# Long attention: the weighted sums of two key steps issued together at every second step

## The diff under test

At an odd step no sums are issued; at an even step the sums of the two steps before follow each other, and the shares of maxima stay where they were. A block has 25 steps (`KT`); the sums of its last step still follow the loop. The assertion holds the count odd, so that all others are covered in pairs.

```diff
@@ attend @@
         SPARE = 1
         PACE = 1 / 160
+        assert KT % 2 == 1
...
                             if part < 2:
                                 logits(g, 2 * kt + part)
-                            else:
+                            elif kt % 2 == 0:
+                                sums(g, kt - 2)
                                 sums(g, kt - 1)
                             for _ in range(share):
                                 maxima(ahead)
```

## The program it belongs to

```python
q, k, v = x @ Wq, x @ Wk, x @ Wv                 # x: 4 images, 3136 tokens, 128 channels
# split into 8 heads of 16 channels
sim  = jnp.einsum('bhid,bhjd->bhij', q, k) * SCALE
attn = jax.nn.softmax(sim, axis=-1)
out  = jnp.einsum('bhij,bhjd->bhid', attn, v)
```

## Baseline

| what | value |
|---|---|
| time, median of 3 runs | 1477.67 us (1476.41 to 1491.58) |
| the profiled execution | 1475.11 us, span 1473.3 us on its slowest core |
| long attention in the span | about 892 to 1352 us |
| TensorE (PE) busy, 1005 to 1050 us | 43.74 of 45 us |
| VectorE (DVE) busy, same stretch | 40.64 of 45 us |
| ScalarE (ACT) busy, same stretch | 29.63 of 45 us |
| granted TensorE clock, same stretch | 1.00 |
| `sums_ps` matmuls | 1600, eight for one step |
| maxima reductions | 686 |

### Its profile

How to read it: one execution, slowest core, us unless ns; L and a number is a source line. 1 busy time by engine, 2 the same in 40 slices (tenths; PEclk the granted TensorE clock), 3 DMA queues, 4 the chain that set the end, 5 groups by cost and what they waited for, 6 DMA issues and landing times. The chain is left out here.

```text
span 1473.3 us, 26503 instructions; the slowest of 8 cores (1464.4 to 1473.3 us)
## 1 busy us (share of the span) xinstructions
PE 1316.7 (89%) x10152; PEld 720.6 (49%) x10152; DVE 991.9 (67%) x2250; ACT 886.2 (60%) x1388; POOL 119.5 (8%) x133
## 2 busy tenths in 40 slices
PE   4699579999999999999978699999999999989999
PEld 2545247676766767667656213333333333323444
DVE  5677546666666666666647597898898888833664
ACT  3499647666666666666644205666667666686552
POOL 2544200000000000000024000000000000000000
PEclk9899889999999999999988658999999999998999
DMA  9477531111111111111106960000000000000000
GB/s 223 174 222 212 201 77 45 34 34 34 34 46 34 34 34 34 46 34 34 27 10 171 216 141 1 6 1 6 2 5 7 1 18 17 1 6 28 6 6 12
DMA packets 87494, 83.85 MB, mean 57 GB/s; under 512 B 56672, under 2 KB 83240, under 8 KB 85960
## 3 DMA queue, kind: packets, MB, share of 16 engines
q1 hardware_dynamic: 86360, 81.39, 21.0%
q10 hardware_dynamic: 1008, 0.77, 0.2%
HBM read 53.24 MB, written 28.90 MB: 56 GB/s over the span
## 5 line engine op out<-in xcount | busy, mean ns | idle before, releaser
L1537 DVE TENSOR_REDUCE maxima_of_parts<-max_ps 128x1 f32<-128x448 f32 x686 | 385.5, 618 | 48.9 <-PE max_ps L1422 41.9
L1560 ACT ACTIVATE weights<-s_ps 128x768 f32<-128x768 f32 (+1 forms) x400 | 309.1, 824 | 147.1 <-PE s_ps L1437 146.9
L1422 PE MATMUL max_ps<-k_stack,q_stack 96*128 96x448 bf16 (+1 forms) x728 | 240.7, 380 | 5.9 <-PEq L1050 5.5
L928 ACT ACTIVATE probs<-minus_logits,minus_max 128x784 f32<-128x784 f32 x196 | 184.5, 943 | 53.0 <-DVE minus_max L834 53.0
L1437 PE MATMUL s_ps<-q_stack,k_stack 99*128 99x384 bf16 (+1 forms) x800 | 199.0, 335 | 6.7 <-ACT weights L1560 6.1
L653 DVE COPY probs_turned<-turned_ps 128x512 f32<-128x512 f32 x196 | 115.5, 589 | 93.9 <-PE turned_ps L743 93.0
L1449 PE MATMUL sums_ps<-weights,values 128*32 128x384 f32 (+1 forms) x1600 | 175.7, 511 | 0.3 <-ACT weights L1560 0.3
L743 PE MATMUL turned_ps<-identity_w,probs 128*128 128x128 f32 x1176 | 160.2, 280 | 1.9 <-ACT probs L928 1.6
L743 PEld LDWEIGHTS turned_ps<-identity_w,probs 128*128 128x128 f32 x1176 | 136.1, 144 | 45.6 <-issue 35.9
L1422 PEld LDWEIGHTS max_ps<-k_stack,q_stack 96*128 96x128 bf16 (+1 forms) x728 | 66.9, 97 | 176.8 <-DVE maxima_of_parts L1537 133.5
L834 DVE CUSTOM_DVE_ANT_1 minus_logits<-logits_ps,bias_table 128x392 f32<-128x392 f32 x196 | 102.7, 561 | 58.6 <-PE logits_ps L721 58.4
(11 more groups left out here) (210 smaller groups left out, 1429.8 us busy)
## 6 DMA issues: line engine op xcount, KB each, us to landing
scratch_samples<-samples_sb SPq DMA_DIRECT2D x8, 2401.0 KB, 10.3
samp<-scratch_samples SPq DMA_DIRECT2D x49, 392.0 KB, 3.4
off_w_taps<-in_off_w_taps SPq DMA_DIRECT2D x14, 504.0 KB, 5.0
bias_table<-in_bias_table SPq DMA_DIRECT2D x1, 5408.0 KB, 41.8
k_stack<-scratch_k_parts SPq DMA_DIRECT2D x42, 112.0 KB, 4.6
patch<-in_patches SPq DMA_DIRECT2D x4, 882.0 KB
scratch_values<-values_ones SPq DMA_DIRECT2D x7, 448.0 KB, 5.7
values<-scratch_values SPq DMA_DIRECT2D x2, 1536.0 KB, 10.7
```

The lines of the kernel that those rows point to most:

```text
L928: act.activation(prob[:, n % 2, g], logit[:, g], ACT.Exp, bias=least[:, n % 2, g:g + 1], scale=-1.0, accum_out=den[:, n % END, g:g + 1]).t ...
L1422: last = pe.matmul(bank[size * place_of:size * place_of + size, 0:ROWT], qs[u][0:KD, j, first:first + size], ks[u][0:KD, j, keys], start=T ...
L1537: dve.tensor_reduce(most[:, half, i, kc:kc + 1], bank[:, 0:ROWT], AX.X, ALU.max).then_inc(max_out, 1)
L1560: act.activation(prob[:, k % RING, :, 0:width], sps[s % 2][:, :, 0:width], ACT.Exp, scale=float(HC ** -0.5)).then_inc(weights_ok, 1)
```

## Forecast, written ahead of the run

TensorE bounds at 2.30 us per step, VectorE nearly as full at 2.15; ScalarE in the last block. Losses of 11 us over seven blocks, about 3 of slack and 2 to 3 in the last block: together 16, 1493 us, range 1474 to 1509.

## Measured

New time over old: 1.0179, so slower.

The changed kernel takes 1510.37 us (median of 6 runs, 1500.97 to 1520.69), the kernel before 1484.62 us in the six runs that now stand beside it. The ratio is 1.0179, interval [1.0122, 1.0235]: 26 us more on 1478. The change is slower by over 1%, and the median lies just above the top of the range given, 1509; three of the six runs (1500.97, 1503.29 and 1504.26 us) lie inside it. The profiled execution took 1520.69 us; its slowest core, 2, had already started the windows' logits 18.7 us later than the core profiled before (212.1 against 193.4 us), in a part that the change doesn't touch. So the lines here are of core 1 (span 1492.9 us after, 1467.3 us before).

What follows compares the result with a forecast made beforehand.

Steps and rivals of the forecast that it cites:

- 1.: Long attention, TensorE: one of two gaps and the end of one of two sums groups go, 0.2 us saved per two steps.
- step 2: Long attention, eight maxima per two steps: VectorE idles 0.7 us in the doubled sums; 4.95 us against 4.60, 0.35 lost.
- step 3: Long attention, steps with three maxima: TensorE stays the limit; 0.2 us gained per pair, four and a half pairs per block.
- 4.: Last block, without maxima: ScalarE sets 1.78 us per step; emptied logits banks add about 0.1 per step, 2 to 3 us.
- 5.: Seven blocks with maxima: the small VectorE steps between reductions lose their slack, about 3 us.
- The strongest way to the other side: Long attention: VectorE's 4.30 us fits TensorE's 4.40, about 85 pairs each gain 0.2 us, time 1461 us; no separate chance given.

## Afterwards

### Why the prediction was right in kind and too small

The main cause: with two groups of weighted sums in a row TensorE makes no maxima product (one matmul of 448 keys, for one VectorE reduction) for 1.43 us. VectorE, which already had 4.30 us of reductions to do per 4.60 us, runs dry for 0.59 us, and TensorE then waits for it to free one of the three maxima banks of PSUM, where matmul results land. A pair, which is two key steps, with eight products takes 4.93 us instead of 4.60 (5.06 instead of 4.82 in the two blocks of 416 queries). Over 43 such pairs that is 12.9 of the 23.6 us that the eight blocks lose on core 1; steps 3 to 5 below tell of the other 10.7. The number that shows it: with every reduction halved and all else equal, these pairs took 4.36 us in the changed order and 4.60 in the old one, a gain of 0.24 where there had been a loss of 0.33, and the kernels took 0.980 and 0.9804 of the kernel before. The equality of the totals is partly luck: the gain of these pairs, 10 us, happens to cover the smaller losses below, which stay when reductions are short.

1. *TensorE saves one gap and the end of one group, 0.2 us per pair.* Right: 1.76 us became 1.53. The doubled order does show its gain once VectorE is quick: with halved reductions the six intervals that make maxima were 3.5 to 5.1 us shorter in the changed order, depending on the core.
2. *VectorE idles 0.7 us, and an eight-product pair takes 4.95 us.* Right in mechanism: 0.59 us and 4.93 us. With ScalarE's work halved these pairs stayed at 4.93, with VectorE's work halved they fell to 4.36, so it is VectorE's supply and not the logits buffers. The nearness of the number is in part luck: the forecast's own 5 x 0.54 + 2.3 is 5.0, not 4.95. It also counted 49 such pairs, all of 384 queries; there are 43, 13 of them wide and losing 0.24 each. So the term was 17 us and measures 12.9.
3. *Where steps have three products, TensorE stays the limit and 0.2 us per pair is gained.* This step failed. The pair takes 4.34 us against 4.23 before, a loss of 0.11 (0.17 in the wide blocks). The forecast named no wait for ScalarE in the inner blocks, where it was busy for only 29.6 of 45 us. But its work comes in bursts too: after the doubled sums both logits buffers are free and it has nothing to do (1.44 us idle). The logits two buffers further on wait for exponentials that follow each other every 0.70 us. With the exponentials halved, the pair fell to 3.98 us, near the 4.03 that 4.23 less 0.2 promised. The term was a gain of 6.3 us over seven blocks (4.5 pairs in each); the traces have 16 such pairs, which lose 2.1 us. The swing is 8.4 us.
4. *In the last block ScalarE sets 1.78 us per step, and the emptied logits buffers cost 0.1 more, 2 to 3 us in all.* Right in kind, and the total is partly luck: the block lost 3.1 us on core 1 (51.8 to 54.9), and 2.5 to 6.0 over the cores. The 1.78 us was read from one row that has 0.27 us of waiting for TensorE in it; a pair without a gate step took 3.32 us, 1.66 per step. Such pairs lose 0.64 us each, more than the 0.2 forecast, while the two steps around one group of gate matmuls gave 1.4 us back on core 1. With the exponentials halved these pairs took 3.32 us again, so here it is ScalarE.
5. *The small VectorE steps lose their slack, about 3 us.* Too small. The rest of the loss on core 1 is 5.6 us, of which 4.5 lie at the block ends, where TensorE waits for the last of these steps: 0.26 us before and 0.90 after at the end of the second block. On most other cores the block ends lose 6.1 us. No run changed these steps by themselves, so that their chain is the cause there is read from the traces alone.

The sum: forecast 17 - 6 + 3 + 2.5, some 16 us; measured on core 1 12.9 + 2.1 + 5.6 + 3.0 = 23.6, and up to 29.6 on the others; by the ratio 1.0179 some 26. The error in the number of eight-product pairs hid part of the other errors. The largest miss is step 3: 8.4 us less would have put the median of 1510.37 us at 1502, well below the top of the range, 1509.

The strongest way to the other side was that VectorE keeps up through the doubled sums, as its 4.30 us of work fit in TensorE's 4.40, and that each pair gains 0.2 us. It fails on the point of step 2. The two busy times fit; the times at which the products come don't, with three banks between them.

The Trainium skill, "Perfetto Trace Analysis", section "Optimization Strategy", says that the same gap repeating on the engine that should be saturated can mean too little PSUM for the next tile. The trace agrees: 0.59 us of idle VectorE and the waits for a bank behind it return in every eight-product pair, 4.93 us apart. Other numbers of maxima banks than three weren't tried, so what a fourth would give is not shown.

The same skill, "TensorE: Matmul & The Clock Gate", section "Back-to-back issue gap", gives N / 2.4 + 2.5 ns for an isolated warm matmul of N columns, by which 448 columns take an estimated 189 ns, and says that this over-counts in a stream of large matmuls, where it has 131 ns for 512 columns. The trace, at a granted clock of 1.00 (core 1, 901 to 907 us), has 0.19 us from one product to the next in the stream: it agrees with the formula and not with the lower figure, and the measurement decides.

### What to carry to other kernels

When a consumer is nearly as busy as the producer, work is not free to move: put each product on a time axis, with the banks that it needs, and look for the longest stretch without one and for how full the banks are when it starts. Busy shares and sums of work said "4.30 fits in 4.40"; such a walk, made afterwards, gives 4.94 us for the measured 4.93, and for an order not yet run (the two groups at even steps, but apart) it gave 4.83 ahead of the measured 4.82. Do the walk for every consumer with buffers of its own, also for one that is two thirds busy: here the exponentials turned a gain of 0.2 us per six-product pair into a loss of 0.1.

### What was not expected

- Putting a product between the two groups, which breaks up the long stretch, cost more than leaving them together: 5.16 us per pair against 4.93, and 1.029 of before against 1.018. The logits pair behind the second group made the next stretch 1.41 us, with banks that were no fuller.
- Halving the reductions in the kernel before gained 2%, some 29 us by the ratio (known to 1%) and 21 us between the two traces of core 1 (1467.3 to 1446.6), though TensorE was hardly ever seen waiting for a bank in its inner steps. On core 1 most of it lies ahead of the first sums, where the first block's maxima are made with nothing beside them: from the first reduction to the first sums 54.2 us became 37.0 us (832.7 to 886.9, and 836.7 to 873.7). The six intervals between the first seven of the blocks' copies of their sums gave 5.5 us (350.0 to 344.5). Where the next block's maxima are turned, in the middle and at the end of a block, two steps became up to 0.8 us shorter; plain pairs stayed at 4.60.
